# Cross-attention scores of a decoder layer: from three bf16 parts on 128 rows to two fp32r parts on row tiles of 64 rows

### What is the reference?

```python
q = rms_norm(x @ w_q.T + b_q, g_q).reshape(b, -1, HEADS, HEAD_DIM)
k = rms_norm(ctx_txt @ w_k.T + b_k, g_k).reshape(b, -1, HEADS, HEAD_DIM)      # k_img in the same way
...
s = jnp.einsum('bqhd,bkhd->bhqk', q, k) * SCALE
s = jnp.where(kv_mask[:, None, None, :], s, jnp.float32(-1000000000.0))
p = jax.nn.softmax(s, axis=-1)
o = jnp.einsum('bhqk,bkhd->bqhd', p, v)
...
img_x = attention(q, k_img, v_img)
txt_x = attention(q, k, v, kv_mask)
out = (txt_x + img_x).reshape(b, -1, DIM) @ w_o.T + b_o
```

### What was edited?

Each operand is split into two fp32r parts; three products of the parts, four rows for the maxima and one for the mask fit into 64 rows, so two heads share the 128 partitions. A head's score product uses one half of the rows, and successive products alternate between the two halves; so do the products for the maxima. One reduction takes the maxima of two heads. The transposes work on two heads at a time, in 32-bit words. Both score banks now share one wait, and the order of the four products of a tile is head 0, 1, 2, 3 with banks 0, 1, 0, 1. One subtraction and one copy of the key split on VectorE fall away, and the maxima are split in three operations instead of six.

```diff
-    CHUNKS = [(0, L_IMG)] + [(L_IMG + i * TXT_COLS, TXT_COLS) for i in range(3)]
-    N_CH = UNITS * len(CHUNKS)
-    LEAD = 4
-    NORM_CHUNK = 14
+    EDGES = [L_IMG, 706, 1154, L_ALL]
+    CHUNKS = [(0, 0, L_IMG)] + [(lo - lo % 2, lo, hi) for lo, hi in zip(EDGES, EDGES[1:])]
+    PAIRS = UNITS // 2
+    N_CH = PAIRS * len(CHUNKS)
+    LEAD = 2
+    NORM_CHUNK = 7
...
+    ROWS = 64
+    ROW_MAX = 3 * XD
+    ROW_MASK = ROW_MAX + 4
+    N_EXTRA = 5
...
         def max_bank(g, i):
 
-            return score[i % 2] if g == 0 and i < EARLY else wide[:, i % 4]
+            return score if g == 0 and i < EARLY else wide[:, 2 * (i % 2):2 * (i % 2) + 2]
...
-                    for e in range(8):
-                        mm = nc.tensor.transpose(wide_bf[2 + half][:, e * P:e * P + n],
-                                                 k_stack[0:n, t % 3, 8 * half + e, :], ident_bf[0:n, 0:n])
+                    for e in range(4):
+                        two = 8 * half + 2 * e
+                        mm = nc.tensor.transpose(
+                            wide[:, 2 + half, e * P:e * P + n],
+                            k_stack[0:n, t % 3, two:two + 2, :].bitcast(F32).rearrange("p h r -> p (h r)"), keep.ident[0:n, 0:n])
                     mm.then_inc(kturn_done, 1)
...
             def max_chunk(b, g, i):
 
-                c, n = i // UNITS, i % UNITS
-                h, q, (lo, cols) = g * GH + n % GH, n // GH, CHUNKS[c]
+                c, n = i // PAIRS, i % PAIRS
+                q, two, (lo, _, hi) = n // 2, g * GH // 2 + n % 2, CHUNKS[c]
...
-                pe.wait_ge(mx_ready, at(b, N_GROUPS * N_CH, max(g * N_CH + i + 1 - (2 if g == 0 and i < EARLY else 4), 0)))
-                nc.tensor.matmul(max_bank(g, i)[:, 0:cols], qT0[:, h, q * P:(q + 1) * P], kT[:, h, lo:lo + cols],
-                                 start=True, stop=True).then_inc(wide_done, 1)
+                pe.wait_ge(mx_ready, at(b, N_GROUPS * N_CH, max(g * N_CH + i + 1 - (1 if g == 0 and i < EARLY else 2), 0)))
+                for e in range(2):
+                    r = slice(e * ROWS, (e + 1) * ROWS)
+                    mm = nc.tensor.matmul(max_bank(g, i)[:, e, 0:hi - lo], qT0[r, two, q * P:(q + 1) * P],
+                                          kT[r, two, lo:hi], start=True, stop=True)
+                mm.then_inc(wide_done, 1)
...
             def scores(b, g, t):
-                        mm = nc.tensor.matmul(score[pair][0:n, e * T:(e + 1) * T], kT[:, g * GH + j, t * P:t * P + n],
-                                              qT[:, g % 2, j, :], start=True, stop=True)
-                    mm.then_inc(s_done, 1)
+                n += n % 2
+                pe.wait_ge(exp_done, at(b, N_S, (g * K_TILES + t) * 2))
+                for e in range(2):
+                    for side in range(2):
+                        r = slice(side * ROWS, (side + 1) * ROWS)
+                        mm = nc.tensor.matmul(score[0:n, side, e * T:(e + 1) * T], kT[r, g * GH // 2 + e, t * P:t * P + n],
+                                              qT[r, g % 2, e, :], start=True, stop=True)
+                        if e == 1:
+                            mm.then_inc(s_done, 1)
...
                         mm = nc.tensor.matmul(outs[32 * j:32 * j + V_COLS, side_, :], v1[0:rows, v_tile, g * GH + j, :],
-                                              probs[0:rows, (slot + j // 2) % 6, j % 2, :], start=first, stop=last)
+                                              probs[0:rows, (slot + j % 2) % 6, j // 2, :], start=first, stop=last)
...
-            def split_rest(b, t):
-
-                n, stack = SIZE[t], k_stack[0:SIZE[t], t % 3]
-                dve.wait_ge(hi_done, at(b, K_TILES, t + 1))
-                rest = heads_of(k_rest[0:n, t % 2, :], n)
-                if t >= 2:
-                    dve.wait_ge(lo_ready, at(b, K_TILES, t - 1))
-                nc.vector.tensor_tensor(rest, heads_of(kn[0:n, t % 2, :], n), stack[:, :, 0:XD], ALU.subtract)\
-                  .then_inc(rest_ready, 1)
-                dve.wait_ge(rest_ready, at(b, K_TILES, t + 1))
-                nc.vector.tensor_copy(stack[:, :, 3 * XD:5 * XD].rearrange("p h (s d) -> p h s d", s=2),
-                                      rest.unsqueeze(2).broadcast_to([n, XH, 2, XD])).then_inc(mid_ready, 1)
...
             def maximum(b, g, i):
-                c, n = i // UNITS, i % UNITS
-                q, e, cols = n // GH, n % GH, CHUNKS[c][1]
+                c, n = i // PAIRS, i % PAIRS
+                q, two, (start, lo, hi) = n // 2, slice(2 * (n % 2), 2 * (n % 2) + 2), CHUNKS[c]
                 dve.wait_ge(wide_done, at(b, N_GROUPS * N_CH, g * N_CH + i + 1))
-                nc.vector.tensor_reduce(mx_part[:, q, e, c - 1:c] if c else mx[:, q, e, 0:1], max_bank(g, i)[:, 0:cols],
-                                        AX_X, ALU.max).then_inc(mx_ready, 1)
+                nc.vector.tensor_reduce(mx_part[:, q, two, c - 1] if c else mx[:, q, two, 0], max_bank(g, i)[:, :, lo - start:hi - start],
+                                        AX_X, ALU.max, negate=(c == 0)).then_inc(mx_ready, 1)
...
-                    pool.wait_ge(mid_ready, at(b, K_TILES, t + 1))
-                    nc.gpsimd.tensor_tensor(stack[:, :, 5 * XD:6 * XD], k_rest[0:n, t % 2, :].rearrange("p (h d) -> p h d", h=XH),
-                                            stack[:, :, 3 * XD:4 * XD], ALU.subtract).then_inc(lo_ready, 1)
+                    pool.wait_ge(hi_done, at(b, K_TILES, t + 1))
+                    nc.gpsimd.tensor_tensor(stack[:, :, 2 * XD:3 * XD], kn[0:n, t % 3, :].rearrange("p (h d) -> p h d", h=XH),
+                                            stack[:, :, 0:XD].bitcast(F32), ALU.subtract).then_inc(lo_ready, 1)
                 if step == KEY_STEPS - 1:
```

More of the change, by code:

```diff
@@ L568, in cross_attention @@
     S_OUT, S_ATTN = K_TILES + 2, K_TILES + 4
-    EARLY, EARLY_STEP, PER_STEP = 2 * UNITS, K_TILES - 2, 2
-    I_PROJ, I_STATS, I_NORM, I_TURN = EARLY + 1, EARLY + 2, EARLY + 9, EARLY + 13
+    EARLY, EARLY_STEP = 2 * PAIRS, K_TILES - 2
+    I_PROJ, I_STATS, I_NORM, I_TURN = EARLY, EARLY + 1, EARLY + 4, EARLY + 6
     N_S = N_GROUPS * K_TILES * 2
@@ L604, in cross_attention @@
         valid = sb("valid", [P, K_TILES])
-        extra = sb("extra", [P, K_TILES, N_EXTRA], BF16)
+        extra = sb("extra", [P, K_TILES, N_EXTRA])
         yk = sb("yk", [P, 4, D])
@@ L611, in cross_attention @@
         rstd_v = sb("rstd_v", [P, K_TILES])
[L612 to L615, removed]
+        kn = sb("kn", [P, 3, D])
+        k_stack = sb("k_stack", [P, 3, XH, ROWS], F32R)
+        kT = sb("kTx", [P, XH // 2, L_PAD], F32R)
         v1 = sb("v1", [P, K_TILES + 1, XH, V_COLS])
@@ L624, in cross_attention @@
         qn = sb("qn", [P, QT, D])
[L625 to L628, removed]
+        q_stack = sb("q_stack", [P, QT, XH, ROWS], F32R)
+        qT0 = sb("qT0", [P, XH // 2, T], F32R)
+        qT = sb("qTx", [P, 2, GH // 2, T], F32R)
         mx = sb("mx2", [P, QT, GH, 2])
         mx_part = sb("mx_part", [P, QT, GH, 3])
-        m_rest = sb("m_rest", [P, QT * GH * 2])
-        m_parts = sb("m_parts", [P, QT * GH * 2, 3], BF16)
         probs = sb("probs2", [P, 6, 2, T])
@@ L645, in cross_attention @@
         rstd = sb("rstd2", [P, QT])
-        score = [psum(f"xscore{i}", [P, 512]) for i in range(2)]
+        score = psum("xscore", [P, 2, 512])
         wide = psum("wide", [P, 4, 512])
@@ L651, in cross_attention @@
         turn = psum("xturn", [P, 512])
-        turn_bf = turn[:, :].bitcast(BF16)
-        wide_bf = [wide[:, i, :].bitcast(BF16) for i in range(4)]
         consts_in, w_o_in = sem("consts_in2"), sem("w_o_in")
@@ L663, in cross_attention @@
         ms_ready, rstd_ready, rv_ready, kn_ready = [sem(n) for n in ("ms_ready", "rstd_ready", "rv_ready", "kn_ready")]
-        hi_done, rest_ready, mid_ready, lo_ready = [sem(n) for n in ("hi_done", "rest_ready", "mid_ready", "lo_ready")]
+        hi_done, lo_ready = [sem(n) for n in ("hi_done", "lo_ready")]
         extra_done, kturn_done, kcopy_act, kcopy_dve = [sem(n) for n in ("extra_done", "kturn_done", "kcopy_act", "kcopy_dve")]
@@ L668, in cross_attention @@
         qp_done, yq_ready, ssq_q_done, ms_q_ready = [sem(n) for n in ("qp_done", "yq_ready", "ssq_q_done", "ms_q_ready")]
-        rstd_q_ready, qn_ready, q_hi, q_rest_ready = [sem(n) for n in ("rstd_q_ready", "qn_ready", "q_hi", "q_rest_ready")]
-        q_mid, q_lo, q_zeroed, qturn_done, qT0_copied = [sem(n) for n in ("q_mid", "q_lo", "q_zeroed", "qturn_done", "qT0_copied")]
+        rstd_q_ready, qn_ready, q_hi = [sem(n) for n in ("rstd_q_ready", "qn_ready", "q_hi")]
+        q_lo, q_zeroed, qturn_done, qT0_copied = [sem(n) for n in ("q_lo", "q_zeroed", "qturn_done", "qT0_copied")]
         wide_done, mx_ready = [sem(n) for n in ("wide_done", "mx_ready2")]
@@ L704, in v_bank @@
         def v_bank(t):
-            return wide[:, t % 2] if t < V_EARLY else score[t % 2]
```

(85 more changed lines are left out.)

36 lines of the change are left out of this document (10 added, 26 removed).

### What did one profiled run look like?

How to read it: one execution, slowest core, us unless ns; L and a number is a source line. 1 busy time by engine, 2 the same in 40 slices (tenths; PEclk the granted TensorE clock), 3 DMA queues, 4 the chain that set the end, 5 groups by cost and what they waited for, 6 DMA issues and landing times. The chain is left out here.

```text
span 1361.5 us, 24842 instructions
## 1 busy us (share of the span) xinstructions
PE 1192.7 (88%) x7948; PEld 758.6 (56%) x7948; DVE 928.2 (68%) x1806; ACT 645.9 (47%) x1537; POOL 442.8 (33%) x590
## 2 busy tenths in 40 slices
PE   6889899898884889987998979988997799999996
PEld 2464454464453644565445634565443688888884
DVE  4856748738633977686786777596872577777775
ACT  1641631631721746684666736685664233333331
POOL 3635536527522610062003410062000133433332
PEclk9999999899896889999999989999997799999998
DMA  8000000000001010001000010000001233333320
GB/s 318 17 1 0 15 0 0 15 0 0 0 0 44 2 49 2 2 2 51 2 1 2 1 52 2 2 1 1 1 1 37 93 110 116 118 116 108 108 96 31
DMA packets 19534, 51.69 MB, mean 38 GB/s; under 512 B 3629, under 2 KB 7597, under 8 KB 19311
## 3 DMA queue, kind: packets, MB, share of 16 engines
q1 hardware_dynamic: 15965, 39.49, 8.6%
q10 hardware_dynamic: 3474, 11.00, 2.2%
HBM read 49.16 MB, written 1.32 MB: 37 GB/s over the span
## 5 line engine op out<-in xcount | busy, mean ns | idle before, releaser
L1416 ACT ACTIVATE probs<-xscore 128x512 f32<-128x512 f32 (+1 forms) x416 | 225.3, 593 | 118.4 <-PE xscore L889 116.2
L1139 DVE TENSOR_REDUCE mx_part<-wide 128x1 f32<-128x448 f32 x352 | 198.0, 618 | 22.1 <-PE wide L856 21.2
L1603 PE MATMUL gate_up<-h_parts,w_parts 128*128 128x512 f32 x792 | 195.7, 397 | 3.8 <-DVE w_parts L1653 3.8
L1603 PEld LDWEIGHTS gate_up<-h_parts,w_parts 128*128 128x128 f32 x792 | 151.7, 192 | 38.1 <-issue 4.0
L1760 POOL TENSOR_TENSOR act_w<-prod,mix_w 128x512 f32<-128x512 f32 x66 | 107.4, 1627 | 189.4 <-DVE prod L1712 162.5
L889 PE MATMUL xscore<-qTx,kTx 128*128 128x256 bf16 (+1 forms) x832 | 137.1, 282 | 23.2 <-DVE qTx L1164 13.1
L909 PE MATMUL outs<-probs,v 128*32 128x256 f32 (+2 forms) x1792 | 144.1, 396 | 0.1
L889 PEld LDWEIGHTS xscore<-qTx,kTx 128*128 128x128 bf16 (+1 forms) x832 | 63.5, 100 | 120.8 <-ACT probs L1416 80.5
L471 POOL TENSOR_TENSOR probs<-probs,rden 128x256 f32<-128x256 f32 (+1 forms) x128 | 101.8, 828 | 84.9 <-DVE rden L400 84.9
L515 ACT ACTIVATE probs<-score,negm 128x128 f32<-128x128 f32 (+1 forms) x256 | 104.2, 422 | 41.2 <-DVE negm L384 41.0
L1796 ACT ACTIVATE th<-gate_up 128x512 f32<-128x512 f32 x66 | 39.5, 599 | 174.3 <-PE gate_up L1603 174.3
(11 more groups left out here) (176 smaller groups left out, 1969.9 us busy)
## 6 DMA issues: line engine op xcount, KB each, us to landing
mix_w<-mix_rows SPq DMA_DIRECT2D x33, 512.0 KB, 3.9
weights<-in_pairs SPq DMA_DIRECT2D x33, 384.0 KB, 4.0
ctxT<-in_ctxT SPq DMA_DIRECT2D x3, 1601.0 KB, 6.8
w_qkv<-in_qkv_wT ACTq DMA_DIRECT2D x3, 1024.0 KB, 9.7
w_out<-in_out_wT ACTq DMA_DIRECT2D x1, 2048.0 KB, 19.3
ctxT<-in_ctxT ACTq DMA_DIRECT2D x1, 1601.0 KB, 20.7
b_qkv<-in_qkv_b ACTq DMA_DIRECT2D x3, 512.0 KB, 10.8
xT<-in_xT SPq DMA_DIRECT2D x4, 256.0 KB, 2.7
```

The costliest lines, as they stand in the source:

```text
L1139: nc.vector.tensor_reduce(mx_part[:, q, e, c - 1:c] if c else mx[:, q, e, 0:1], max_bank(g, i)[:, 0:cols], AX_X, ALU.max).then_inc(mx_read ...
L1416: nc.scalar.activation(probs[0:n, m % 6, :, :].rearrange("p e t -> p (e t)"), score[pair][0:n, :], ACT.Exp).then_inc(exp_done, 1)
L1603: mm = nc.tensor.matmul(gate_up[:, c, s, :], w_parts[:, slot, w, lo:lo + P], h_parts[:, h, k, c * HALF:(c + 1) * HALF], start=(i == 0), st ...
```

### What were the times without the change?

| what | before |
|---|---|
| time, median of 3 | 1361.54 us |
| profiled execution: time, span | 1363.36 us, 1361.5 us |
| mean granted TensorE clock | 0.954 |
| PE, DVE, ACT, POOL busy in the span | 1192.7, 928.2, 645.9, 442.8 us |
| exponentials (L1416, ACT) | 416 x 593 ns = 225.3 us |
| score products (L889, PE) | 832, busy 137.1 us |
| products for the maxima (L856, PE) | 448, busy 108.2 us |
| reductions of the maxima of 448 columns (L1139, DVE) | 352 x 618 ns = 198.0 us |

### What did the forecast say?

Plain groups were taken as bound by the score-exponential loop, joint steps by a nearly full TensorE. Plain groups +6 us, joint steps and first keys about 24 less, remaining maxima some 2 gained: likeliest 1342 us, between 1315 and 1370.

### Faster or slower?

Slower: a run takes 3.7% more time than it did.

The changed kernel took 1413.82 us (median of 4 runs, 1405.44 to 1418.68) beside 1362.22 us for the kernel before, now the median of 4 runs as well: a ratio of 1.0367, interval 1.0313 to 1.0422. It is slower by 51.6 us.

A forecast was written before the change was run, and what follows sets the result against it.

The forecast's parts named there:

- this wait and its loop: Plain groups: scores wait for both exponentials of the tile before; loop 1.09 + about 0.10 + 0.50 = 1.7 us, all 13 tiles.
- 13 such groups at 0 to +1 us each: Plain groups: the loop stays near its 1.68 us period, so 13 groups cost 0 to +1 us each, +6 in all.
- three such tiles: Plain groups: the last three tiles, without maxima, ran nearer to ScalarE's 1.2 us and now also take 1.7 us.
- The gain in the joint stretches: Three joint stretches and first key phase: 0.25 to 0.35 us off each of 20 steps, about 24 us less.
- 0.2 us of scores a step: Joint steps: TensorE sheds about 0.2 of its 0.61 us of scores, as much for early maxima.
- Eight four-byte transposes: Joint steps: sixteen transposes in 1.06 us become eight of four-byte data, with no sure gain.
- The two splitting operations: Joint steps: VectorE loses two splitting operations, listed among the grounds for the gain per step.
- row tiles do run side by side: Scores and maxima: the change halves their TensorE time if the two row tiles run side by side.
- The pair reduction: Maxima on VectorE: a pair costs 1.08 us instead of 1.24, from about 1.04 ns a column.
- The strongest slower way: Plain groups: four-byte weight loads cost each score product its own slot; loop about 2.0 us, 40 us more, 1385 us; slower 0.18.
- VectorE stop being a bound: Plain groups: with pair reductions at 1.08 us, VectorE stops being a rival bound, but the loop stays.

### Why was the prediction wrong?

The forecast was 1342 us, faster with a chance of 0.66; measured were 1413.82 us, slower by 51.6 us.

**The main cause is the shared wait: no score product of a key tile may start before both exponentials of the tile before are done.** With each bank behind its own exponential again, and the product order that this needs, the changed kernel took 1376.89 us: 36.9 of the 51.6 us. Put alone into the kernel before, the shared wait cost 22.7 us (1385.38 us). With the order of the products undone and the shared wait kept, the changed kernel took 1401.49 us, so the wait alone took 24.6 us there; the 12 us of the order are not clear of the spread. The loss has two parts, a longer loop and a lower clock of TensorE. The wait adds to both, the shorter products to the second, and the second seems the larger.

The prediction saw this wait and its loop: it said 1.7 us a tile for all 13 tiles, and 1.75 us were measured at 2.4 GHz (562.86 to 564.61 in the trace after). The step that failed is the next one, "13 such groups at 0 to +1 us each". The 12 plain groups (groups of four heads without key work beside them) lost 48.4 us, 4.0 us each, and the last group of all, which has no maxima beside it, lost 11.9 us with its tail. For the loop alone, at the full clock, the step was near: in the bf16 kernel with the shared wait a plain group took 23.50 us instead of 22.61 at a clock of 1.00, since the two steps from tile to tile that had taken 1.16 us took 1.65. (The prediction counted three such tiles.) In the changed kernel the third plain group took 24.16 us at a clock of 0.93, +1.6 us, and 26.62 us at 0.81, +4.0 us. The bf16 kernel lost 13.3 us in its 12 plain groups; taken as the price of the longer loop, it leaves some 35 of the 48.4 us that go with the clock, 22.5 of them also with own waits. That is an estimate, as no run changes the clock and nothing else.

**TensorE's clock is what the prediction left out.** Its sum has no term for it. In the changed kernel the plain groups ran at a mean granted clock of 0.81 instead of 0.96, and the last group at 0.54 instead of 0.81. There were stretches of 0.50 (1.2 GHz) at the start of a group; TensorE had just sat idle for 1.25 us before the second tile's scores, until the exponentials were done. In such a stretch the tile loop took 2.04 us instead of 1.75, because the scores, which lie on the loop, took 0.79 us instead of 0.50. The cleanest price is from the kernel in which each bank waits for its own exponential: the third plain group took 22.21 us at a clock of 1.00, 23.43 us at 0.93 and 26.34 us at 0.81 (the first in the last batch, where the kernel before took 0.2 us less than in the others). This also goes with most of the 14 us that this kernel is still above the kernel before: its plain groups lose 22.5 us in all, but the two that ran at the full clock throughout took 23.13 and 22.21 us where the kernel before took 22.83 and 22.39. That part was not taken away by a run. The Trainium skill, "TensorE: Matmul & The Clock Gate", section "A second HAM failure mode: psum-queue depth-cycling", describes a kernel whose clock swung between half and full since TensorE idled briefly between groups of products; the trace shows such a swing, with 0.50 at 712 to 716 us and 1.00 at 720 to 724 us.

What lowers the clock is more the shorter products than the wait. With the shared wait the bf16 kernel had a mean of 0.95 in its plain groups, before 0.96. The fp32r kernel on 64 rows had 0.88 with own waits, and 0.83 with the shared wait in the same order; when only the rows of its products went from 64 to 128 (each product then sums two heads' scores), the two rose to 0.94 and 0.93. But that did not bring the time back (with the shared wait 1401.49 and 1397.41 us, with own waits 1376.89 and 1374.63 us), and the plain groups even took 332.3 us instead of 322.7 and 318.9 instead of 302.0, with products over 128 rows longer (four scores 0.74 us instead of 0.50). Four zero-weight products in the idle tiles raised the clock to 0.91 and took 14 us off the whole, but only 3 us off the plain groups. So the half clock is shown as a cost, and no run shows how to be rid of it for nothing.

**The gain in the joint stretches was too large in the sum.** These are the stretches in which the last group of a batch runs together with the next batch's keys. The gain was put at 24 us for the first key phase and three joint stretches, on the ground that TensorE sheds 0.2 us of scores a step. Measured were 6.2 and 7.6 us, 13.8 in all. A step with the query transposes took 3.37 us where it had taken 3.32: the four scores hold TensorE 0.43 us before the first product for the keys, where it had been 0.45, though they run side by side, and the keys' products behind them take 0.97 us instead of 0.87. With all 128 rows in the products and own waits, the scores took 0.57 and the keys' products 0.86 us, where 64 rows took 0.44 and 0.97: what the row tiles save is lost again right behind them. Eight four-byte transposes took 1.04 us where sixteen had taken 1.06. The two splitting operations that VectorE lost lay beside a full TensorE, for which VectorE had waited 0.51 us a step.

**Right in the prediction:** row tiles do run side by side. A pair of products for the maxima lasted 0.36 us on two row tiles and 0.57 us over 128 rows. The Trainium skill, "TensorEngine Tiling (Array Packing)", section "Key Properties", says that different tiles can load weights and multiply in parallel; the trace agrees, also for the weights: a four-byte load lasts 186 ns where a bf16 one lasted 98, but four of them take 0.30 us on row tiles, 0.33 before. The pair reduction was forecast at 1.08 us and took 1.09. The strongest slower way named a loop of about 2.0 us and a time of 1385 us. That the loop did take 2.04 us in places is luck: the rival laid it to four-byte weight loads, where the trace has the half clock and 1.75 us outside it. Its sum is also off: 0.3 us in 13 tiles of 13 groups are 51 us, not 40, and end near 1393 us.

**A further wait, not foreseen,** showed once the shared wait was gone. The prediction had VectorE stop being a bound; there products for the maxima waited 0.18 and 0.32 us for a reduction, and the value products behind them in TensorE's order, while VectorE made six reductions in 6.07 us without a pause. At the full clock that kernel takes 22.21 us for a group where the kernel before took 22.39 in that batch, so the halved products gain next to nothing there.

### What carries over to other kernels?

Where two buffers alternate between two engines, each with its own wait, count what a merged wait does to the tiles in which the slower engine was already the limit: here 1.16 us became 1.75 us in two of the 12 steps of a group, and the saved TensorE time gained nothing in the others, where 1.68 us became 1.75. Shortening products on an engine that then waits in a loop can gain nothing, and can cost its clock; read the granted clock stretch by stretch, not for the whole. Before halving an operand's rows, see if the engine's time in that loop ends anything.

### What did the runs show of the hardware?

Three things were not expected. With each bank behind its own exponential, the same group of one execution took 22.21 and 26.34 us in different batches, as far as the trace shows through the granted clock (1.00 and 0.81); only 0.2 of the 4.1 us are the batch, by the kernel before. Added TensorE work that kept the clock up did not lengthen the whole: zero products, 60.3 us of them by the busy time, went with 14 us less. And fp32r products over 128 rows took longer than bf16 ones of the same shape at 2.4 GHz: four scores 0.74 against 0.61 us, and their weight loads 0.54 against 0.33 us.
